# Four transformer blocks on eight cores: the bias products go into the attention loop, and TensorE's work ahead of the loop is reordered

## What was changed

- Squares for the norms: five on GpSimd, one on VectorE, two on ScalarE, in place of eight on VectorE. The key norms go into one bank in 32-row parts, as the query norms did, and one maximum is taken of each; the bound is then taken per head behind the turning product.
- TensorE goes from the norms to the flag's product, with the value products of groups 0 and 1 between them. Those of groups 2 and 3 stand in the loop's branch, behind the first four score products.
- Values are spread into VAUG straight from the banks, by ScalarE for groups 0 and 1 and by VectorE for groups 2 and 3. GpSimd copies them back to V.
- The products of V with the table stand in the loop, in eight rounds, in the last eight steps of the second run of heads; the steps that fold them are in the third. VectorE takes them from the bank, in place of ScalarE.
- The table is loaded into the room of later weights (eT and WT), and these weights are loaded three passes later.

```diff
-BIAS_STEPS = (3, 6)
+BIAS_RUN, BIAS_FROM, BIAS_STEPS = 1, 4, (5, 8)
+BIAS_ROUNDS = tuple(((0, j),) for j in range(4)) + tuple(((kind, j), (kind, j + 1)) for kind in (1, 2) for j in (0, 2))
+TABLE_HEAD = 192
+FIRST_WEIGHTS = 7
...
-        tableW = ring[:, 2:4, :].rearrange("p a b -> p (a b)").rearrange("p (t h) -> p t h", h=H0)
+        flat_eT, flat_WT = eT[:, :, :, :].rearrange("p n k e -> p (n k e)"), WT[:, :, :].rearrange("p n e -> p (n e)")
+        table_head = flat_eT.rearrange("p (t h) -> p t h", h=H0)
+        table_tail = flat_WT[:, 0:(2 * P - TABLE_HEAD) * H0].rearrange("p (t h) -> p t h", h=H0)
...
+        def spread_values(copy, engine, g):
+            engine.wait_ge(s_vp, g + 1)
+            got = value_bank(g).rearrange("p (c h d) -> p c h d", c=4, d=D0)
+            for k in range(RUN):
+                n = len(range(k, H0, RUN))
+                last = copy(VAUG[:, 4 * g:4 * g + 4, 0:n, AT[k]:AT[k] + D0], got[:, :, k::RUN, :])
+            return last
...
-            sp.dma_start(tableW, table).then_inc(s_tab, 16)
+            sp.dma_start(flat_eT, table[:, 0:TABLE_HEAD].rearrange("p t h -> p (t h)")).then_inc(s_tab, 16)
+            sp.dma_start(flat_WT[:, 0:(2 * P - TABLE_HEAD) * H0], table[:, TABLE_HEAD:2 * P].rearrange("p t h -> p (t h)")).then_inc(s_tab, 16)
...
+                    if i == FIRST_WEIGHTS:
+                        sp.wait_ge(s_bias, 1)
+                    if 0 <= i - FIRST_WEIGHTS < WEIGHT_LOADS // 2:
+                        for n in range(2 * (i - FIRST_WEIGHTS), 2 * (i - FIRST_WEIGHTS) + 2):
                             sp.dma_start(*weights[n]).then_inc(s_w, 16)
...
+            for q in range(NQ):
+                project("q", q, 0)
+            def values_of(g):
+                if g < 2:
+                    pe.wait_ge(s_da, g + 1)
+                if g == 3:
+                    pe.wait_ge(s_dd, D_at["proj"])
+                for c in range(4):
+                    last = T_.matmul(value_bank(g)[:, P * c:P * (c + 1)], XT[:, P * (4 * g + c):P * (4 * g + c + 1)], W0[:, 2, :], start=True, stop=True)
+                last.then_inc(s_vp, 1)
+            def norms_of(name, k):
+                bk = fill_d(D_at[name])
+                for q in range(NQ):
+                    last = T_.matmul(bk[32 * q:32 * (q + 1), :], heads16[:, 0:32], squares[:, NQ * k + q, :], start=True, stop=True)
+                last.then_inc(s_fd, 1)
             pe.wait_ge(s_i16, 1)
-            def key_norms(q):
-                bk = fill_a(A_at["kn"] + q)
-                pe.wait_ge(s_square, q + 1)
-                T_.matmul(bk, heads16[:, :], squares[:, q, :], start=True, stop=True).then_inc(s_fa, 1)
-            project("q", 0, 0)
-            for q in range(NQ):
-                if q + 1 < NQ:
-                    project("q", q + 1, 0)
-                key_norms(q)
-            def values_of(g):
-                bk = fill_a(A_at["v"] + g)
-                for c in range(4):
-                    last = T_.matmul(bk[:, P * c:P * (c + 1)], XT[:, P * (4 * g + c):P * (4 * g + c + 1)], W0[:, 2, :], start=True, stop=True)
-                last.then_inc(s_fa, 1)
-            bk = fill_d(D_at["qn"])
-            pe.wait_ge(s_square, 2 * NQ)
-            for q in range(NQ):
-                last = T_.matmul(bk[32 * q:32 * (q + 1), :], heads16[:, 0:32], squares[:, NQ + q, :], start=True, stop=True)
+            pe.wait_ge(s_sqp, NQ)
+            values_of(0)
+            norms_of("kn", 0)
+            pe.wait_ge(s_sqp, NQ + 1)
+            pe.wait_ge(s_sqd, 1)
+            pe.wait_ge(s_sqa, 2)
+            norms_of("qn", 1)
+            values_of(1)
+            pe.wait_ge(s_umax, 1)
+            bk = fill_d(D_at["flag"])
+            for z in range(2):
+                last = T_.matmul(bk[0:1, P * z:P * (z + 1)], norm_tops[:, z:z + 1], ident[:, :], start=True, stop=True)
             last.then_inc(s_fd, 1)
-            pe.wait_ge(s_umax, 1)
-            T_.matmul(fill_d(D_at["flag"])[0:1, 0:P], umax[:, :], ident[:, :], start=True, stop=True).then_inc(s_fd, 1)
-            pe.wait_ge(s_da, A_at["v"])
-            for g in range(4):
-                values_of(g)
-            pe.wait_ge(s_tab, 32)
-            pe.wait_ge(s_const, 32)
-            pe.wait_ge(s_dd, D_at["qn"])
-            pe.wait_ge(s_da, A_at["x2"])
-            for n in range(C):
-                part = banks[32 * (n % 4):32 * (n % 4) + 32, 7, :]
-                T_.matmul(part[:, 0:2 * P], V[:, n, E - 32:E], tableW[:, :, n], start=(n < 4), stop=(n >= C - 4))
-            for n in range(C):
-                part = banks[32 * (n % 4):32 * (n % 4) + 32, 7, :]
-                last = T_.matmul(part[:, 2 * P:2 * P + E], tableW[:, 2 * P - 1:2 * P, n].to_broadcast([P, 32]), V[:, n, :], start=(n < 4), stop=(n >= C - 4))
-            last.then_inc(s_bias, 1)
-            pe.wait_ge(s_vaug, 4)
-            pe.wait_ge(s_biast, 1)
-            free_banks(A_at["x2"], D_at["proj"])
             def scores(m):
...
+                if m == 0:
+                    pe.wait_ge(s_va, 2)
+                if m == 1:
+                    pe.wait_ge(s_da, A_at["x2"])
+                if m == 2:
+                    pe.wait_ge(s_dd, D_at["proj"])
...
+                if u == 0:
+                    pe.wait_ge(s_vd, 2)
+                    pe.wait_ge(s_va, 2)
+                if s == 0 and k == 0 and r in (BIAS_RUN + 1, BIAS_RUN + 2):
+                    pe.wait_ge(s_biast, 1 if r == BIAS_RUN + 1 else 3)
...
+            def bias_product(j, bk):
+                if j == 0:
+                    pe.wait_ge(f_done, BIAS_RUN)
+                    pe.wait_ge(s_vback, 1)
+                    pe.wait_ge(s_tab, 48)
+                for kind, first in BIAS_ROUNDS[j]:
+                    for n in range(4 * first, 4 * first + 4):
+                        part = bk[32 * (n % 4):32 * (n % 4) + 32, :]
+                        if kind < 2:
+                            at, rel = ((slice(0, TABLE_HEAD), table_head), (slice(TABLE_HEAD, 2 * P), table_tail))[kind]
+                            T_.matmul(part[:, at], V[:, n, E - 32:E], rel[:, :, n], start=(n < 4), stop=(n >= C - 4))
+                        else:
+                            last = T_.matmul(part[:, 2 * P:2 * P + E], table_tail[:, 2 * P - 1 - TABLE_HEAD:2 * P - TABLE_HEAD, n].to_broadcast([P, 32]), V[:, n, :],
+                                             start=(n < 4), stop=(n >= C - 4))
+                if j == 7:
+                    last.then_inc(s_bias, 1)
...
-                for m in range(4):
+                for m in range(2):
+                    scores_of(m)
+                if first_values:
+                    values_of(2)
+                    values_of(3)
+                for m in range(2, 4):
                     scores_of(m)
                 for u in range(STEPS * PASSES + 1):
                     i, s = divmod(u, STEPS)
                     if u >= 1:
                         scores_of(2 * u + 2)
                         values(u - 1, tile_of)
-                    if u in BIAS_STEPS:
-                        bias_step(1 + BIAS_STEPS.index(u))
                     if 1 <= i < PASSES and s == 2 and ends_run(i - 1):
                         turn_sum(run_of(i - 1))
                     r = run_of(i)
                     step = u - STEPS * (i - i % H0 % RUN)
+                    if r == BIAS_RUN and step >= BIAS_FROM:
+                        bias_product(step - BIAS_FROM, CARRY_BANK(r))
+                    if r == BIAS_RUN + 1 and step in BIAS_STEPS:
+                        bias_step(1 + BIAS_STEPS.index(step), CARRY_BANK(r))
...
+                if n >= NQ + 2:
+                    act.wait_ge(s_main, n + 1)
+                    A.activation(squares[:, n, :], main_part[1][:, BANK * (n - NQ):BANK * (n - NQ + 1)], ACT.Square).then_inc(s_sqa, 1)
+            act.wait_ge(s_zero, 1)
             for g in range(2):
-                take_values(g)
-            for g in range(2, 4):
-                take_values(g)
+                spread_values(A.copy, act, g).then_inc(s_va, 1)
             preload(ACT.Exp)
-            act.wait_ge(s_bias, 1)
-            A.activation(BT[:, :], banks[:, 7, 0:2 * P + E], ACT.Copy).then_inc(s_biast, 1)
...
+            for n in range(NQ + 1):
+                k, q = divmod(n, NQ)
+                col = slice(BANK * q, BANK * (q + 1))
+                pool.wait_ge(s_main, n + 1)
+                G.tensor_tensor(squares[:, n, :], main_part[k][:, col], main_part[k][:, col], ALU.mult).then_inc(s_sqp, 1)
+            pool.wait_ge(s_vd, 2)
+            pool.wait_ge(s_va, 2)
+            for k in range(RUN):
+                last = G.tensor_copy(V[:, :, :].rearrange("p c (h d) -> p c h d", d=D0)[:, :, k::RUN, :], VAUG[:, :, 0:len(range(k, H0, RUN)), AT[k]:AT[k] + D0])
+            last.then_inc(s_vback, 1)
...
-            for n in range(NQ + 1):
-                low_and_squares(n)
-            for q in range(NQ):
-                largest_key(q)
-                if q < NQ - 1:
```

(89 more changed lines are left out.)

52 lines of the change are left out of this document (12 added, 40 removed).

## The computation

```python
q, k, v = (split_heads(x @ W) for W in (Wq, Wk, Wv))     # x is layer-normalised
attn = softmax(einsum('bhqd,bhkd->bhqk', q, k) * scale)
rel_index = clip(r[None, :] - r[:, None] + (s - 1), 0, 2 * s - 2)
bias = rel_table[rel_index].reshape(-1).reshape(h, s, s)
out = einsum('bhqk,bhkd->bhqd', attn + bias[None], v)
...
```

## The kernel as it stood

| what | value |
|---|---|
| median of 3 runs | 681.13 us |
| the profiled execution, its time and the span of its slowest core | 679.99 us, 678.2 us |
| share of the span busy, TensorE / ScalarE / VectorE / GpSimd | 92% / 79% / 39% / 2% |
| exponentials of the loop (L1111) | 512, 470.9 us busy |
| products with the values (L621), scores (L585) | 276.2 us, 197.6 us |
| squares on VectorE (L1415) | 8 of 0.68 us |
| row maxima of the key norms (L1422) | 4 of 0.68 us, 24.45 to 30.52 us |
| a 128x512 cast on GpSimd (L1209) | 1.04 us |
| first scores of the loop start | 50.58 us |

### Profiler output for the unedited kernel

One profiled execution on the slowest core, in us unless ns is written; L12 is line 12 of the kernel. 1 busy time (PEld: TensorE's weight loads), 2 busy tenths in 40 slices (PEclk: granted clock), 3 DMA queues, 4 the chain that ended last, 5 costly groups with the idle time before them and its releaser, 6 DMA issues.

```text
span 678.2 us, 11326 instructions; the slowest of 8 cores (673.5 to 678.2 us)
## 1 busy us (share of the span) xinstructions
PE 622.3 (92%) x4520; PEld 225.5 (33%) x4524; DVE 262.4 (39%) x838; ACT 535.7 (79%) x635; POOL 15.6 (2%) x17
## 2 busy tenths in 40 slices
PE   2659999999999999999999999999999999889956
PEld 1232322333323232332333333233323344365433
DVE  5721001100373433228321215832213577477262
ACT  3328989999999999999999999999999644122423
POOL 3110000000000000000000000000000000000200
PEclk9887989999999999999999999999999999989989
DMA  7671354422212322122112212212221000000000
GB/s 225 201 164 42 79 159 131 119 71 75 80 64 63 87 74 83 63 65 92 63 63 85 72 63 80 76 62 68 87 64 63 2 2 1 0 1 1 1 4 9
DMA packets 25788, 47.59 MB, mean 70 GB/s; under 512 B 2848, under 2 KB 5152, under 8 KB 25600
## 3 DMA queue, kind: packets, MB, share of 16 engines
q1 hardware_dynamic: 25440, 46.51, 23.1%
q10 hardware_dynamic: 288, 0.26, 0.1%
HBM read 42.24 MB, written 4.52 MB: 69 GB/s over the span
## 4 chain that ended last, share of the span: by engine, by line
PE 80%; DVE 11%; issue 4%; ACT 3%; DMA 2%; SPq 0%; DVEq 0%
PE banks L621 37%; PE banks L585 25%; PE banks L658 2%; PE banks L629 2%; ACT ring L1111 2%; DMA head_q<-q_parts 1%; PE banks L895 1%; PE banks L491 1%; DVE stats L1240 1%; DVE XF L1623 1%; PE banks L756 1%; PE banks L650 1%; PE banks L540 1%; DMA ident<-in_ident 1%; PE banks L748 1%
## 5 line engine op out<-in xcount | busy, mean ns | idle before, releaser
L1111 ACT ACTIVATE ring<-banks 128x1024 f32<-128x1024 f32 x512 | 470.9, 1150 | 14.6 <-PE banks L585 14.5
L621 PE MATMUL banks<-ring,VAUG 128*32 128x512 f32 x2048 | 276.2, 611 | 0.2 <-ACT ring L1111 0.2
L585 PE MATMUL banks<-head_q,head_k 32*128 32x512 f32 x1024 | 197.6, 500 | 10.4 <-issue 7.1
L585 PEld LDWEIGHTS banks<-head_q,head_k 32*128 32x128 f32 x1024 | 85.2, 183 | 213.1 <-ACT ring L1111 179.4
L1514 DVE COPY acc_sb<-banks 128x512 f32<-128x512 f32 x24 | 16.6, 691 | 143.5 <-PE banks L621 143.4
L621 PEld LDWEIGHTS banks<-ring,VAUG 128*32 128x32 f32 x2048 | 40.7, 109 | 64.3 <-issue 62.0
L1378 DVE TENSOR_REDUCE group_max<-banks 128x1 f32<-128x512 f32 x36 | 24.9, 692 | 66.2 <-PE banks L658 66.2
L1517 DVE TENSOR_REDUCE added<-banks 128x108 f32<-128x432 f32 (+1 forms) x24 | 13.4, 558 | 79.5 <-PE banks L629 79.5
L1131 ACT ACTIVATE ring<-banks 128x640 f32<-128x640 f32 x32 | 20.8, 701 | 22.2 <-PE banks L749 22.2
L491 PE MATMUL banks<-QP,ident 128*128 128x512 bf16 x90 | 22.0, 400 | 3.8 <-issue 3.7
L1037 ACT ACTIVATE dev<-spread 128x4 f32<-128x4 f32 (+2 forms) x10 | 2.0, 203 | 23.7 <-DVE spread L1250 17.7
(11 more groups left out here) (282 smaller groups left out, 472.4 us busy)
## 6 DMA issues: line engine op xcount, KB each, us to landing
head_k<-k_parts SPq DMA_DIRECT2D x64, 256.0 KB
head_q<-q_parts SPq DMA_DIRECT2D x64, 256.0 KB
ring<-in_table SPq DMA_DIRECT2D x1, 2048.0 KB, 12.5
eT<-in_ew SPq DMA_DIRECT2D x4, 384.0 KB, 6.0
X<-in_x SPq DMA_DIRECT2D x4, 256.0 KB, 6.3
k_parts<-KP SPq DMA_DIRECT2D x4, 256.0 KB, 3.0
k_parts<-XN SPq DMA_DIRECT2D x4, 256.0 KB, 3.3
q_parts<-QP SPq DMA_DIRECT2D x4, 256.0 KB, 8.0
```

The source lines that it names most:

```text
L585: last = T_.matmul(banks[:, 2 * (m % 3) + y, :], SK[b][rows_of, P * s:P * (s + 1)].bitcast(F32R), SQ[b][rows_of, :].bitcast(F32R), start=T ...
L621: last = T_.matmul(banks[32 * j:32 * (j + 1), 6 + r % 2, :], VAUG[:, tile_of(s, j), h // RUN, START[k]:START[k] + 32], ring[:, u % RING, B ...
L1111: A.activation(ring[:, u % RING, 2 * BANK * x_:2 * BANK * (x_ + 1)].rearrange("p (a n) -> p a n", a=2), banks[:, 2 * (m % 3):2 * (m % 3) + ...
```

## Expected

It took one chain ahead of the loop as the bound: VectorE's squares and maxima, the flag's product, TensorE's value and bias products, and a 7.09 us gap. 681.1 - 13.1 + 2 + 5 = 675.0 us; predicted 675.2, between 671.8 and 679.2.

## Measured

Run time went down by 0.7%.

The kernel takes 676.62 us, the median of 7 runs (671.83 to 679.08); the kernel before takes 681.10 us in 7 runs (680.16 to 681.81). The ratio is 0.993 [0.9908, 0.9952]. Where an execution had one die slowed as a whole, the ratios, medians and spans given from here on leave it out.

What follows compares the result with a forecast made beforehand.

Steps and rivals of the forecast that it cites:

- The start, 13.1 us: Ahead of the loop: flag's product at about 28.5 us, flag near 30, first scores at 37.5 in place of 50.58.
- The gap of 7 to 8 us behind the flag: TensorE before the first scores: price of reading the flag and entering the branch; it stays but can start sooner.
- Value products behind the first scores, 2 us: In the loop: half of 5.43 us of value products, and the first product with values waits for VectorE's spreading.
- Bias products, 5 us: In the loop: 3.84 and 0.88 us, with gaps some 4.9, no slack to hide them, so plus 5 us.
- The steps that fold the bias products into their small tables: In the loop: the folding steps were there before and cost the same; no term in the sum.
- only move to later passes: In the loop: the weights' loads, which stall one pass, only move to later passes; no term in the sum.

## Looking back

### Why the prediction was right in its total, and wrong in several of its terms

The change was to bring the start of the loop forward by 13.1 us, to lose 2 us to the value products and 5 us to the bias products inside the loop, and so to end at 675.2 us (671.8 to 679.2; the sum itself gives 675.0). It measured 676.62 us against 681.10. **The gain comes from the earlier start of the loop: the first scores start at 36.9 us in place of 49.4 (mean of the cores in the profiled execution), 12.5 us sooner, and some 8 us of that is given back later on the slowest core.** On core 3, which had no stall, the loop's step 48 comes 12.6 us sooner (128.2 against 140.8), step 255 still 12.6 us, and the end 9.9 us.

- *The start, 13.1 us: right in size, and half of the cause was tried.* The flag came at 29.10 us (forecast 30), the first scores at 36.61 on the slowest core (forecast 37.5). With the value and bias products put back in front of the branch, and the quick flag kept, the first scores start at 43.2 us and the cores take 3.6 to 5.3 us longer. So half of the gain at the start is that TensorE has nothing to do behind the flag. The other half, 6.2 us, is what else was changed ahead of the loop, the shorter path to the flag above all; its parts weren't tried one by one.
- *The gap of 7 to 8 us behind the flag, read as the price of reading the flag and entering the branch, which "stays". The reading was right for the kernel before, and the forecast that it stays was right in length only.* Before, the 7.09 us stood behind the last bias product with nothing to wait for; on all eight cores a packet of 16,384 bytes of the instruction queue lands inside the gap, and the first scores follow 1.3 to 1.5 us behind it. After, TensorE stands 8.66 us, and the chain of waits gives 7.74 of them to the first head's load, which is issued at 28.83 us and runs beside the stores of the query parts. With the products in front the gap without a wait is 4.71 us. So the entry is still paid, but it no longer ends last: the load hides it. That 7.74 us of load and 7 to 8 us of entry are the same length is luck.
- *Value products behind the first scores, 2 us: not seen.* They are on the chain for 3.71 us, behind the first two score steps, and at 1.2 GHz (in the kernel with the products in front, where the clock is full, the same 16 take 2.05). But steps 0 to 8 took 16.3 us in place of 17.9. The folding steps had left this stretch, and the half clock (1.2 GHz) after the stand ended sooner: on core 3 it lay from 46.0 to 56.2 us, some 7 us of it in the loop, and after the change from 29.5 to 39.7 us, 3.1 us of it in the loop. How much is due to which wasn't separated.
- *Bias products, 5 us "as TensorE and ScalarE are both busy for 6.00 of 6.00 us, so there is no slack": this step failed.* By the rows they are 4.72 us long (3.84 and 0.88; 4.9 had been written), and they cost 1.3 us: the eight steps take 15.8 us with them and 14.5 us with nothing but them left out, and 14.5 again with them put ahead of the branch. TensorE's share counts waiting as work. Without a round its four score products spread over 0.90 us, waiting for ScalarE, where they take 0.50 with one; it has 1.43 us of work in a step that ScalarE's two exponentials set at 1.81. With a round of 0.71 us it has 2.14 (1.9 with a shorter one) and sets the step itself, and only what exceeds 1.81 is paid.
- *The steps that fold the bias products into their small tables "cost the same": nearly.* They moved out of steps 0 to 8 into steps 24 to 36, where the cores that had no stall take 1.3 us more than before (23.3 us against 22.0), and steps 0 to 8 are the shorter for it.
- *The code behind the loop, not in the sum: 3.2 us lost.* The stage from the last loop step to the end took 152.1 us in place of 148.9. TensorE's code there is the same, but its branch target now lies three instructions before the end of a 16,384-byte block, and TensorE stops 2.71 us behind its first product. With 16 never-run instructions put in ahead of it the stop is gone, the stage takes 149.3 us and the kernel 672.74; with 36 put into the kernel before, the same stop (2.99 us) appears and it takes 684.24 us against 680.92.
- *The weights' loads "only move to later passes": right in the mean, wrong for the slowest core.* They stall six cores for 1.3 to 1.8 us in pass 5 before, and four for 0.7 to 1.6 us in pass 8 after. On the profiled slowest core that stall of 1.56 us was followed by 13.7 us at half clock.
- *The quantised weights' loads, not in the sum: new stalls in pass 3.* The change issues them some 10 us later, behind the head's load of pass 3 (54.43 us in place of 44.81), into a loop that starts 12 us sooner. Four cores now wait 0.7 to 1.3 us for the next head, and three 1.7 to 3.0 us for VectorE, which waits for these loads ahead of its part of the loop and takes the first bank late. With the loads moved to passes 20 to 23 both stalls were gone (steps 8 to 16 take 14.8 us on every core), and the kernel's time about the same (671.24 us against 672.74, ratios 0.9889 and 0.9874); with the next loads also held behind the head's it was 670.7 us. Leaving them where they were before the change wasn't tried.

The half clock behind the stall, in the windows of core 7 of the changed kernel (columns as before: length; busy and count of PE, PEld, DVE, ACT, POOL; clock; DMA share; GB/s):

```profile
88.00:103.40 15.40, 14.03 (x120) 4.95 (x112) 2.88 (x9) 15.37 (x17) 0.00 (x0) 1.00 0.52 130
103.40:117.00 13.60, 13.42 (x62) 5.45 (x62) 0.26 (x1) 6.26 (x8) 0.00 (x0) 0.50 0.38 109
117.00:131.00 14.00, 14.00 (x104) 4.28 (x100) 1.79 (x4) 13.84 (x16) 0.00 (x0) 1.00 0.50 133
```

ScalarE finishes 8 exponentials in the 13.60 us at clock 0.50 and 16 in the 14.00 us behind it. Steps 24 to 36, which hold the stall and this stretch, take 30.2 us on core 7 and 23.3 on core 3: 6.9 us for both together. With 3.4 us more in steps 8 to 16, where it waits 1.18 us for a head and 2.72 us for the first bank, and 0.9 in steps 0 to 8, that is 11.2 of the 12.0 us by which core 7 trails core 3.

The total came out near by luck, because errors cancelled: 5 and 2 us had been put down for products that cost 1.3 us and nothing visible, while 3.2 us behind the loop and some 4 us on the slowest core (its gain was 4.3 us against the fastest core's 9.3) had been left out. What stays open is the spread itself: with all the named stalls treated the cores of the profiled execution still lie 6.2 us apart (660.4 to 666.6), and why one core's head load comes late and another's in time isn't shown.

### What to carry to other kernels

Read which engine paces a step from which one has no gap in it, and TensorE's slack from how far the same products spread, not from its busy share; only the excess over the engine that paces a step is paid. When work ahead of a branch is moved behind it, ask next which transfer then ends last, and look at every load that the edit moves along: it may now meet a loop that starts sooner. And after any edit that changes the number of instructions, look at the engine's idle time of the kind "issue" behind the later branches: if the same code stops in a new place, a few never-run instructions put ahead tell whether it is only the placement.

### What the runs showed of the hardware

- A branch target three instructions before the end of a block of 256 instructions stopped TensorE for 2.71 us (2.99 us in the other kernel), with one product run in between; targets at 217 and 13 of the block did not. With the stop the 1.2 GHz stretch there lasted 10.2 to 13.7 us, without it 6.8 us on 15 of 16 cores. All four kernels had the first gap behind the branch, 3.2 to 3.6 us on core 3.
- Wherever TensorE stood behind a branch with nothing to wait for, it went on 1.3 to 1.7 us after a packet of 16,384 bytes of the instruction queue had landed: on all eight cores at the loop's branch in the kernel before and in the one with the products in front of it, and on core 3 at the last branch in four kernels. A stop of 1.47 us in straight code, among matmuls of 64 columns, ended 1.41 us after such a packet.
- A stall of 1.56 us for a head's load was followed by 13.7 us at the 1.2 GHz level on core 7, while stalls of 0.7 to 3.0 us on other cores of the same execution were followed by 3.4 us at it, or none. The Trainium skill, page "TensorE: Matmul & The Clock Gate", section "HAM oscillation — how this bites in real kernels", describes waits for a DMA between stretches of matmuls that put TensorE back to half rate. The traces agree that the low clock comes behind such a wait, and show that how long it stays low, 3.4 to 13.7 us, can't be told from the stall's length.
- The load of one head's queries, 256 KB in SBUF, took 7.74 us with the stores of the query parts around it, also of 256 KB each, and 8.01 us beside the weights' loads.
- GpSimd's square of 128x512 took 1.02 to 1.04 us, as its cast did, where one to two had been put down.
